# A separate semaphore for the shared expert's weights, and ten instead of eight shared units ahead of the routed groups

### What is the reference?

```python
def _L0_ffn_ref(hidden, router_w, router_b, sw1, sb1, sw2, sb2, rw1, rb1, rw2, rb2):
    ...                                   # T = 4096 tokens, D = 256, H = 512, E = 8, TOP_K = 2
    router_probs = jax.nn.softmax(flat @ router_w + router_b, axis=-1)
    topk_probs, topk_idx = jax.lax.top_k(router_probs, TOP_K)
    weights = jnp.zeros_like(router_probs).at[jnp.arange(T)[:, None], topk_idx].add(topk_probs)
    sh = jax.nn.gelu(flat @ sw1 + sb1, approximate=False)
    shared_out = (sh @ sw2 + sb2) / N_SHARED
    h1 = jax.nn.gelu(jnp.einsum('td,edh->teh', flat, rw1) + rb1[None], approximate=False)
    expert_out = jnp.einsum('teh,ehd->ted', h1, rw2) + rb2[None]
    mixed = jnp.einsum('ted,te->td', expert_out, weights)
    return (shared_out + mixed).reshape(b, s, d)
...
h = h + _L0_ffn_ref(_layernorm(h, axis=-1), ...)
```

### Which lines change?

The load of the shared expert's weights counts on a semaphore of its own, `shared_here`, instead of on `small`. The router's matmuls and VectorE's routing wait for the four small loads only; TensorE waits for `shared_here` ahead of the first shared unit's hidden layer, ScalarE ahead of its first Gelu. `FIRST`, the number of shared units ahead of the groups, goes from 8 to 10, so that 6 instead of 8 follow the groups. The order of the loads stays.

```diff
--- before.py
+++ after.py
@@ -47,7 +47,7 @@
  'attend': ['loaded', 'v_loaded', 'scores', 'copied', 'count0', 'count1', 'count2', 'thr1', 'thr2', 'masked', 'pushed',
             'replaced', 'needs', 'over', 'over_read', 'max_parts', 'max_turned', 'max_kept', 'filled', 'exped', 'pv', 'taken',
             'saved', 'small', 'paused'],
- 'moe': ['small', 'logits', 'shifted', 'exped', 'weights', 'counted', 'slots', 'wT_made', 'wT_kept', 'bias_made', 'bias_added',
+ 'moe': ['small', 'shared_here', 'logits', 'shifted', 'exped', 'weights', 'counted', 'slots', 'wT_made', 'wT_kept', 'bias_made', 'bias_added',
          'x_loaded0', 'x_loaded1', 'x_loaded2', 'turned', 'x_turned', 'hidden',
          'active', 'made', 'y_free', 'y_kept', 'back0', 'back1', 'back2', 'back3', 'summed'],
  'cos': ['v_made', 'v_kept', 'sum_made', 'loaded', 'built', 'made', 'kept', 'scored', 'mixed', 'summed', 'multiplied', 'asked', 'norm'],
@@ -1334,7 +1334,7 @@
     HC = EH // P
     WIDE = 2 * P
     UNITS = TOKENS // WIDE
-    FIRST = UNITS // 2
+    FIRST = UNITS * 5 // 8
     RING = 3
     HELD = 4
     ROW = D + 2
@@ -1394,8 +1394,9 @@
         def _(sp):
             sp.wait_ge(m.cleared, 16 * m.copies)
             for dst, src in ((rw[:], t["router_w"].rearrange("(c p) e -> p c e", p=P)), (rb[:], t["router_b"].to_broadcast((P, EXPERTS))),
-                             (b2[0:1, :], t["sb2"]), (b2[1:EXPERTS + 1, :], t["rb2"]), (shared_w[:], m.w_rows[0:P, :])):
+                             (b2[0:1, :], t["sb2"]), (b2[1:EXPERTS + 1, :], t["rb2"])):
                 sp.dma_start(dst, src).then_inc(s["small"], 16)
+            sp.dma_start(shared_w[:], m.w_rows[0:P, :]).then_inc(s["shared_here"], 16)
             load_phm(sp, t, m, phm_A, phm_S)
 
             def load_group(k):
@@ -1416,7 +1417,7 @@
 
         @block.tensor
         def _(pe):
-            pe.wait_ge(s["small"], START + 16 * 5)
+            pe.wait_ge(s["small"], START + 16 * 4)
             for i in range(TILES):
                 for ch in range(DC):
                     mm = nc.tensor.matmul(logits_ps[:, i, :], m.xT[:, ch, i * P:(i + 1) * P], rw[:, ch, :],
@@ -1463,6 +1464,7 @@
                     pe.wait_ge(s["active"], START + HC * (u - 1))
                 else:
                     pe.wait_ge(s["slots"], START + 1)
+                    pe.wait_ge(s["shared_here"], START + 16)
                 for hc in range(HC):
                     for ch in range(DC):
                         x = m.xT[:, ch, n * WIDE:(n + 1) * WIDE] if kind == "shared" else XT[:, n % 2, ch, :]
@@ -1500,6 +1502,7 @@
                 if g >= 2:
                     act.wait_ge(s["bias_made"], START + 2 * (g - 1))
                 nc.scalar.copy(weightsT[:, g % 2, :], psX[0:EXPERTS + 1, g % 2, :, :].rearrange("p c n -> p (c n)")).then_inc(s["wT_kept"], 1)
+            act.wait_ge(s["shared_here"], START + 16)
             for u, (kind, n) in enumerate(units):
                 w = weights_of(kind, n)
                 if u >= 2:
@@ -1560,7 +1563,7 @@
             nc.vector.tensor_scalar(token2[:], counting[:, 0:TILES], float(P), part_no[:], ALU.mult, ALU.add)
             v.drain()
             nc.vector.tensor_scalar(token2[:], token2[:], 2.0, None, ALU.mult)
-            v.wait_ge(s["small"], START + 16 * 5)
+            v.wait_ge(s["small"], START + 16 * 4)
             v.wait_ge(s["logits"], START + 1)
             top_k_mask(nc, v, exp_on_scalar, logits_ps, rb[:], EXPERTS, TOP_E, work)
             nc.vector.memset(wt[:, :, 0:1], 1.0)
```

### Where does the old version spend its time?

How to read it: one execution, slowest core, us unless ns; L and a number is a source line. 1 busy time by engine, 2 the same in 40 slices (tenths; PEclk the granted TensorE clock), 3 DMA queues, 4 the chain that set the end, 5 groups by cost and what they waited for, 6 DMA issues and landing times. The chain is left out here.

```text
span 3375.9 us, 50460 instructions
## 1 busy us (share of the span) xinstructions
PE 2714.3 (80%) x12880; PEld 1587.7 (47%) x12880; DVE 2357.5 (70%) x8033; ACT 1712.2 (51%) x4263; POOL 480.1 (14%) x641
## 2 busy tenths in 40 slices
PE   5884887887777888778787875689989689859999
PEld 3562333333333333333333334568878466645665
DVE  3655998999999999999999976312212867884342
ACT  2324887888878888878888851012212211002221
POOL 3210000000000000000000000253662023420000
PEclk9875787888878888878879887589999689988999
DMA  1324111101111111111102003135654000000000
GB/s 26 120 99 96 42 43 32 49 25 49 34 41 41 33 49 32 43 35 39 49 25 61 10 16 103 52 138 175 203 173 171 26 1 1 1 29 7 13 13 19
DMA packets 131774, 186.90 MB, mean 55 GB/s; under 512 B 23851, under 2 KB 100098, under 8 KB 126355
## 3 DMA queue, kind: packets, MB, share of 16 engines
q1 hardware_dynamic: 118019, 125.14, 12.7%
q0 software_dynamic: 13456, 58.89, 5.2%
HBM read 126.92 MB, written 68.32 MB: 58 GB/s over the span
## 5 line engine op out<-in xcount | busy, mean ns | idle before, releaser
L793 ACT ACTIVATE sgn<-X,nthr 128x512 bf16<-128x512 f32 x1024 | 722.9, 707 | 107.1 <-DVE nthr L990 105.4
L657 PE MATMUL psS_at<-k_ring,q_ring 128*128 (+1 forms) x1024 | 451.0, 491 | 325.7 <-DVE Z L1101 120.6
L657 PEld LDWEIGHTS psS_at<-k_ring,q_ring 128*128 (+1 forms) x1024 | 107.0, 110 | 624.4 <-issue 537.3
L800 ACT ACTIVATE PT<-psT_at 128x512 f32<-128x512 f32 x512 | 290.2, 590 | 192.2 <-PE psT_at L709 191.2
L793 ACT ACTIVATE sgn<-X,thr 128x512 bf16<-128x512 f32 x512 | 363.1, 712 | 13.8 <-DVE X L901 12.2
L901 DVE TENSOR_SCALAR_CACHE_REDUCE X<-psS_at 128x512 f32<-128x512 f32 x512 | 336.7, 686 | 42.0 <-PE psS_at L657 29.8
L894 DVE TENSOR_SCALAR_CACHE_REDUCE M<-X,thr 128x512 bf16<-128x512 f32 x512 | 359.9, 742 | 0.0
L703 PEld LDWEIGHTS psT_at<-turn,Z 128*128 128x128 bf16 x2048 | 192.1, 118 | 167.7 <-issue 88.2
L703 PE MATMUL psT_at<-turn,Z 128*128 128x128 bf16 x2048 | 250.1, 258 | 21.4 <-ACT PT L800 18.8
L706 PE MATMUL psT_at<-maxT,pick 24*128 24x128 bf16 x2048 | 242.4, 250 | 0.0
L709 PE MATMUL psT_at<-q_ring,k_ring 128*128 (+1 forms) x512 | 242.3, 473 | 0.0
(11 more groups left out here) (360 smaller groups left out, 4861.6 us busy)
## 6 DMA issues: line engine op xcount, KB each, us to landing
q_ring<-q_parts SPq DMA_DIRECT2D x256, 64.0 KB, 2.4
k_ring<-k_parts SPq DMA_DIRECT2D x256, 64.0 KB, 2.3
moe_in<-empty_row SPq DMA_DIRECT2D x32, 314.4 KB
group_rows<-moe_in SPq DMA_DIRECT2D x39, 258.0 KB, 5.2
v_rows<-v_stage SPq DMA_DIRECT2D x8, 1024.0 KB, 4.3
v_now<-v_rows SPq DMA_DIRECT2D x32, 256.0 KB, 3.4
moe_rows<-moe_out SPq DMA_DIRECT2D x8, 1024.0 KB, 8.4
q_parts<-parts SPq DMA_DIRECT2D x16, 384.0 KB, 2.6
```

Of the source, the lines that this page charges most:

```text
L657: return nc.tensor.matmul(psS[:, i, :], flat(ring[0][:, bass.ds(r, 1), i * P:(i + 1) * P]), flat(ring[1][:, bass.ds(r, 1), :]), start=True ...
L793: nc.scalar.activation(sgn[:, 1 if which else 0, ST * u + i, :], X[:, held, ST * u + i, :], ACT.Sign, bias=bias, accum_out=cnt[:, which, S ...
L800: nc.scalar.activation(PT[:, u, j, :], psT[:, j % 2, :], ACT.Exp).then_inc(s["exped"], 1)
```

### How long did it take before?

| | |
|---|---|
| time, median of 3 runs | 3367.72 us (3366.26 to 3368.01) |
| the profiled execution's own time | 3377.75 us |
| its span | 3375.9 us |
| granted TensorE clock, mean | 0.846 |
| busy, share of the span | PE 80%, PEld 47%, DVE 70%, ACT 51%, POOL 14% |

### Faster or slower?

Run time stayed within half a per cent, down by 0.36%.

The kernel with the change takes 3357.59 us (median; 3349.03 to 3361.69), the one before 3367.86 us in the same rounds. The ratio is 0.9964 with a 95% interval of 0.9954 to 0.9973: 12.1 us less, between 9.1 and 15.5. The means of the eight runs each lie 12.1 us apart, the two medians 10.3. The profiled execution took 3349.03 us, the fastest of its eight, while the one profiled before, 3377.75 us, was slower than its kernel's median.

What follows compares the result with a forecast made beforehand. Both changes were taken to lie on the path to the end, every stage waiting for the one before, with VectorE's additions setting the stage's end. 3.2 + 1.6 + 8.3 = 13.1 us off 3367.7 gives 3354.6 us, range 3351 to 3360.

Steps and rivals of the forecast that it cites:

- The router no longer waits for the shared weights: Expert stage's start: router, and behind it slots, scatters and group loads, starts about 3.2 us earlier.
- The groups start no earlier for the placement: TensorE's 15.61 us wait for the first group: two more shared units fill about 13.8 us, some 1.8 us stay.
- VectorE sets the end, so that 8.3 of 13.8 us arrive: Stage's end: eight routed additions of about 4.1 us set it, near 2645.0 instead of 2653.3.
- The rival, chunks that come back too slowly to gain anything: Routed rows or chunk loads feed VectorE too slowly, its end stays, no clock gain: about 3364.5 us; chance of same 0.05.
- The clock: First transposes and hidden matmuls after TensorE's stall: 1.12 and 4.73 us fall to 0.60 and 3.62, saving 1.6 us.

### Why was the prediction right?

The prediction said 3354.6 us, 13.1 us less; measured were 3357.59 us as a median, and 12.1 us less (9.1 to 15.5) by the ratio, so the forecast gain lies within the interval. The stage in the two traces became 13.56 us shorter. The main cause: TensorE stood 15.61 us waiting for the first group's rows, and two shared units that used to follow the groups now run ahead of them, in that wait; it shrank by 13.05 us to 2.56, where the forecast left 1.8. Of the 13.8 us by which TensorE is through earlier behind the groups (27.19 us behind VectorE's first routed addition instead of 41.02), 8.43 us reach the end of the stage; 3.50 us come from the router's earlier start, and 1.72 us from the part between the first group and the first routed addition, 1.52 of them directly behind the wait, where TensorE's clock no longer falls. These sum to 13.65 us, and the part from the router to the first transposes gave 0.09 back.

**The router no longer waits for the shared weights: right.** The router's matmuls waited for five loads, the last of them the large one of the shared weights; now they wait for the four small ones. Forecast 3.2 us, measured 3.50 (6.80 us from the first load's issue to the first matmul, then 3.30). The router started 2.03 us behind the issue of the last small load. The Trainium skill, DMA: Bandwidth & Descriptors, section Anatomy of one DMA, gives a DMA from GpSimd's queue a fixed cost of about 2.0 us; these loads come from SyncE's, and the trace's 2.03 us is of that size. With the new semaphore and still eight units ahead, the router was 3.47 us earlier, the part up to the first transposes took 149.40 us against 149.91, and the kernel was 4.7 us faster (0.7 to 8.4 by its interval). Nothing ahead of the groups ate the gain; behind them the stage gave 2.1 us back, as the clock was low for longer, and was 1.8 us shorter. The timings don't set the two edits apart: ten units ahead with the old semaphore gained 13.1 us (9.1 to 17.5), the whole change 12.1. That the semaphore adds to the placement is shown by the stage alone, 527.37 us with both and 532.51 without it, one trace each.

**The groups start no earlier for the placement, and TensorE's idle time is not the gain: right.** With ten units ahead and the old semaphore TensorE's wait for the first group fell to 1.67 us, so by 13.9 us, while the time from the router to the first transposes stayed at 150.08 us. With the new semaphore and twelve units ahead the wait vanished altogether and that time grew to 161.09 us, since the transposes now stood behind units that had no wait left to hide in; the stage was 534.69 us, 7.3 us longer than with ten. If idle time of TensorE were what counts, it would have been 2.6 us shorter. One reading of the forecast was wrong without touching its sum: TensorE was not through with its shared units when the wait began. A group's rows are transposed two units ahead, so the hidden layer of the last shared unit and the outputs of the last two stand behind the wait, whatever the number of units.

**VectorE sets the end, so that 8.3 of 13.8 us arrive: right.** Forecast 8.3, measured 8.43 us. VectorE adds eight chunks of routed rows, at 4.12 us each, and the shared units that are left, and it cannot begin before the first chunk is back. With eight units ahead two chunks stood behind TensorE's last unit, with ten there are three, and no wait is left between them. The third costs 4.12 us, and VectorE takes up the last shared unit 1.33 us late; together these are the 5.4 us that don't arrive. With twelve units ahead the part took 36.12 us from the first addition to the end, with five chunks behind the last unit. The rival, chunks that come back too slowly to gain anything, would have kept VectorE's end in place. The test by taking the cost away: without the 1.4 us of moments per chunk the part took 47.23 us with eight ahead and 36.11 with ten, a difference of 11.12 us instead of 8.52. So at least 2.6 us of what is lost is VectorE's moments; that the rest of the 5.4 us is its other work is read from the rows, not from a run.

**The clock: the mechanism right, its size a matter of the run.** The forecast was 1.6 us. The granted clock, in stretches of 4 us around the wait, before (columns: stretch, its length, busy time and instructions of each engine, PEclk, DMA share, GB/s):

```profile
core 0: us, PE busy (x) PEld busy (x) DVE busy (x) ACT busy (x) POOL busy (x), PEclk, DMA share, GB/s
2257.00:2261.00 4.00, 0.00 (x0) 0.00 (x0) 0.00 (x0) 0.00 (x0) 2.96 (x3) 0.70 0.93 304
2261.00:2265.00 4.00, 0.00 (x0) 0.00 (x0) 0.00 (x0) 0.00 (x0) 0.00 (x0) 0.50 0.99 401
2269.00:2273.00 4.00, 3.93 (x13) 3.40 (x14) 0.83 (x3) 0.00 (x0) 0.00 (x0) 0.60 0.44 110
2273.00:2277.00 4.00, 4.00 (x20) 3.51 (x20) 0.00 (x0) 1.68 (x4) 0.00 (x0) 1.00 0.12 39
```

and after:

```profile
...
2249.00:2253.00 4.00, 4.00 (x20) 3.51 (x20) 0.00 (x0) 1.68 (x4) 0.00 (x0) 1.00 1.00 413
2253.00:2257.00 4.00, 1.44 (x8) 0.93 (x6) 0.69 (x1) 0.00 (x0) 0.00 (x0) 1.00 0.74 248
2257.00:2261.00 4.00, 4.00 (x21) 3.59 (x22) 0.83 (x3) 0.84 (x2) 0.00 (x0) 1.00 0.50 143
```

Before, the clock is at 0.70 in the first of these stretches, which begins 3.5 us into the wait, then at 0.50, that is 1.2 of 2.4 GHz, and comes back only while the first matmuls run (0.60, then 1.00). After, it stays at 1.00 through the short wait. The price is the time from the first group's transposes to the second's: 7.41, 7.40 and 7.41 us where the wait was 2.56, 1.67 and 1.62 us, and 7.35 with no wait; but 8.93, 10.37, 9.41 and 10.11 us where it was 15.61, 15.49, 14.84 and 8.95 us. A short wait saves 1.5 to 3.0 us here, and the longest wait was not the dearest. That the clock gave 1.52 us between the two profiled kernels, close to the forecast 1.6, is partly luck: against the trace with the new semaphore and eight units ahead it would have been 2.96 us. The Trainium skill, TensorE: Matmul & The Clock Gate, section Part 1: The HAM clock gate, has the same two levels and says that the number of matmuls that run slow before the clock rises differs from run to run; the traces agree, as the same 16 hidden matmuls behind a wait of 14.8 to 15.6 us took 4.73, 5.22 and 6.17 us.

**What the prediction did not size: time outside the stage.** In eight traces the stage began between 2102.3 and 2112.4 us, and what followed it took 716.2 to 722.6 us. Before and after lay at the two ends of the second range. 5.3 us of that are at the head of the next stage, where TensorE's first matmuls ran at the low clock in the trace of before (granted 0.50 from 2714 to 2726 us, 2.04 us for the first four),

```profile
2714.75 2.04 PE L1734 MATMUL psK_cos<-W_phm,xT 128*128 128x256 f32 x4 [0.93 <-PEq L200]
```

and at the full one after (granted 1.00, 1.10 us):

```profile
2692.44 1.10 PE L1737 MATMUL psK_cos<-W_phm,xT 128*128 128x256 f32 x4 [0.93 <-PEq L200]
```

It goes with no number of units ahead: a trace with eight ahead had the fast start, and one with ten had its first two groups of four matmuls slow. So the span difference of 28.7 us between the two profiled executions must not be put down to the change; 13.56 us of it lie in the changed stage. What makes the attention ahead of the stage 10 us longer in one run than in another stays open.

### What carries over to other kernels?

Before placing independent work in a wait, lay out the engine that works last behind the place the work is taken from: moving 13.8 us of TensorE's work forward, nearly all into its wait, shortened the part behind the groups by 8.4 us, as VectorE's additions stood next in line, and two units more, for which the wait had no room, made the stage 7.3 us longer. Give a large load a semaphore of its own when small loads that are needed sooner share its count; here that was 3.5 us for one wait. Judge a small change by the length of the stage it touches in both traces, cut at the same instructions, as the code around the stage, the same in both, differed by 15.1 us between the two traces, more than the 13.6 us gained in it.

### What was not expected?

Every version has a second long wait, in the middle of the groups, that neither edit touches. From the timeline of the kernel after, GpSimd, VectorE and then TensorE:

```profile
2485.98 3.38 POOL L1325 TENSOR_TENSOR phm_bias_parts<-phm_bias_parts,bias_part 3x768 bf16<-3x768 bf16 x2
2490.19 1.05 POOL L1519 DMA_INDIRECT ring_w<-w_rows,expert_row  x1 [0.83 <-issue]
...
2492.86 0.99 POOL L1535 DMA_INDIRECT moe_out<-group_out,goes  x1 [0.30 <-issue]
...
2496.16 0.29 DVE L1654 CAST goes<-group_rows 128x2 int32<-128x2 f32 x1 [20.81 <-DMA moe_out<-group_out,goes]
...
2496.30 0.68 DVE L1656 COPY group_xT<-psX_moe 128x512 f32<-128x512 f32 x1
...
2497.12 5.48 PE L1471 MATMUL psH_moe<-group_xT,ring_w 128*128 128x256 f32 x16 [15.12 <-issue]
```

GpSimd works on the next stage's bias until 2489.36. Only then does it fetch a group's weights (2490.19) and scatter the outputs of an earlier group (the second half at 2492.86). VectorE, idle for 20.81 us, waits for that scatter before it copies the next group's transposed rows, from 2496.30 to 2496.98, and TensorE, which has waited 15.12 us, goes on 0.14 us behind the copy, at 2497.12. So the last link is the late scatter and the copy behind it. GpSimd's work on the bias as the cause is read from the order of these rows and the waits in the kernel; no run moved it. The hidden matmuls behind the wait begin at the low clock again, 5.48 us instead of 3.62, and 5.45 to 6.61 in the other traces. From the transposes ahead of this wait to those behind it took 24.50 us after, 24.59 before, and up to 25.81 in the experiments. With this and the time from the first group's transposes to the second's taken off, the time from the first transposes to the first routed addition is 300.1 to 300.8 us in seven traces and 301.6 with twelve ahead, so what moved it between runs of this study was mostly the clock behind two waits.
